# The last stage of a graph network: first norm's scale and offset folded into the next weights, the residual's addition moved between two roots on GpSimd

**Profiler page.** The page is one execution under the profiler, slowest core; times in us unless marked ns, Lnnn a source line. Parts: engine busy times, 40 slices in busy tenths (PEclk is TensorE's granted clock), DMA queues, the critical chain, the costliest instruction groups (busy, mean ns, idle before and its releaser), DMA issues. The chain is left out here.

```text
span 5111.8 us, 105381 instructions
## 1 busy us (share of the span) xinstructions
PE 3718.6 (73%) x17661; PEld 2884.9 (56%) x17661; DVE 3895.3 (76%) x10456; ACT 2523.2 (49%) x6113; POOL 3573.4 (70%) x3821
## 2 busy tenths in 40 slices
PE   5777777777778777767666667666767776663887
PEld 4555555555555555545555566556656665562665
DVE  4888888888888888876577777777777777773886
ACT  4444444444444444435455555555555555541776
POOL 3777777777777777751377777777777777762666
PEclk8889898888888888889888888898888888875999
DMA  6665555555555555555577777787777877772221
GB/s 198 198 194 174 152 157 152 153 155 157 152 151 152 153 155 153 154 155 186 177 226 231 224 227 228 225 230 222 229 229 222 231 223 227 231 208 68 68 78 46
DMA packets 1040006, 914.04 MB, mean 179 GB/s; under 512 B 147571, under 2 KB 956199, under 8 KB 1039951
## 3 DMA queue, kind: packets, MB, share of 16 engines
q0 software_dynamic: 134992, 334.41, 24.1%
q10 hardware_dynamic: 439632, 340.91, 20.3%
q1 hardware_dynamic: 465327, 238.13, 16.4%
HBM read 516.21 MB, written 396.77 MB: 179 GB/s over the span
## 5 line engine op out<-in xcount | busy, mean ns | idle before, releaser
L612 POOL DMA_INDIRECT c_x<-table_f,c_idx x1664 | 1664.4, 1000 | 558.4 <-issue 507.0
L1188 POOL DMA_INDIRECT e_qv<-table_qv,e_idx x1664 | 1574.6, 946 | 525.9 <-issue 473.8
L771 PE MATMUL c_ps_s<-c_msg,c_hot 128*128 128x256 f32 x3328 | 1009.3, 456 | 477.5 <-DVEq L721 438.0
L771 PEld LDWEIGHTS c_ps_s<-c_msg,c_hot 128*128 128x128 f32 x3328 | 701.3, 221 | 743.4 <-DVE c_out L731 587.5
L1384 PE MATMUL e_ps_o<-e_rhs,e_hot 128*128 128x144 f32 x3328 | 639.7, 330 | 423.9 <-DVE e_out L1272 267.9
L1272 DVE SCALAR_TENSOR_TENSOR e_out<-e_out,same_block,e_ps_o 128x144 f32<-128x144 f32 x1664 | 604.7, 363 | 354.3 <-DMA table_sums<-e_out 165.2
L1384 PEld LDWEIGHTS e_ps_o<-e_rhs,e_hot 128*128 128x128 f32 x3328 | 507.7, 213 | 547.3 <-DVE e_out L1272 479.3
L731 DVE SCALAR_TENSOR_TENSOR c_out<-c_out,same_block,c_ps_s 128x256 f32<-128x256 f32 x1664 | 787.7, 473 | 9.3 <-DMA table_sums<-c_out 8.7
L624 ACT ACTIVATE c_hid<-c_ps_h 128x256 f32<-128x256 f32 x416 | 159.8, 384 | 1187.8 <-PE c_ps_h L751 1138.9
L1201 ACT ACTIVATE e_apart<-column,rel 128x128 f32<-128x128 f32 x1664 | 531.4, 390 | 96.9 <-issue 53.3
L1365 PE MATMUL e_ps_k<-e_keys,e_hot_t 128*128 128x128 f32 x3328 | 547.9, 319 | 1.9 <-DMA e_keys<-table_k 1.9
(11 more groups left out here) (239 smaller groups left out, 4855.9 us busy)
## 6 DMA issues: line engine op xcount, KB each, us to landing
table_sums<-c_out ACTq DMA_DIRECT2D x416, 512.0 KB
table_sums<-e_out ACTq DMA_DIRECT2D x416, 288.0 KB
e_keys<-table_k SPq DMA_DIRECT2D x1664, 64.0 KB
c_attr<-in_attr SPq DMA_DIRECT2D x1664, 4.0 KB
c_x<-table_f,c_idx POOLq DMA_INDIRECT x1664
e_qv<-table_qv,e_idx POOLq DMA_INDIRECT x1664
table_resets<-reset SPq DMA_DIRECT2D x8, 1664.0 KB, 7.7
e_reset<-table_resets SPq DMA_DIRECT2D x104, 128.0 KB
```

Source lines behind the costliest of these rows:

```text
L612: gp.indirect_dma_start(x_src[:, u % 4, k, :], None, g.f0, bass.IndirectOffsetOnAxis(ap=idx[:, h, c:c + 1], axis=0)).then_inc(gathered[u % ...
L771: last = nc.tensor.matmul(ps_s[u % 2][k // 2][:, W0 * (k % 2):W0 * (k % 2) + W0], hot[:, u % 2, k, :], msg[:, u % 2, k, :], start=True, st ...
L1188: gp.indirect_dma_start(qv[:, h, c, :], None, g.qv, bass.IndirectOffsetOnAxis(ap=idx[:, h, c:c + 1], axis=0)).then_inc(gathered[h][q], 16)
```

**Old kernel.**

- time, median of 3: 5107.56 us (5103.58 to 5111.97)
- the profiled execution: 5113.55 us, its span 5111.8 us
- busy in the span: PE 3718.6, DVE 3895.3, ACT 2523.2, POOL 3573.4 us

**Task.**

```python
attn = out.reshape(n, C) @ Wo + bo
x1 = _layernorm(x + attn, g1, b1)
ffn = gelu(x1 @ Wf1 + bf1) @ Wf2 + bf2
x2 = _layernorm(x1 + ffn, g2, b2)
x = _layernorm(x_in + x2)      # without scale and offset
```

**Change tried.** The first norm's result stays without scale and offset. TensorE transposes it as it is; Wf1's rows are multiplied by g1 once, and bf1 gets b1 @ Wf1 added once (four small products of a weight block with the column b1). For the residual, VectorE multiplies y1 by g1 into another tile, one step later than before and between the first and the third norm's inputs, and GpSimd adds the vector bf2 + b1, made once, in place. That addition stood last in GpSimd's step and now stands between the roots of the first and of the third norm. The addition of b1 on VectorE is gone. One more small load (scale1) stands among the weights.

```diff
@@ sync @@
             sp.dma_start(vecs[:, :, :], a["vecs"].unsqueeze(0).broadcast_to([P, 6, C])).then_inc(w_in, 16)
+            sp.dma_start(scale1[:, :], a["scale1"]).then_inc(w_in, 16)
@@ gpsimd @@
-            gp.wait_ge(w_in, 80)
+            gp.wait_ge(w_in, 96)
+            gp.wait_ge(folded, 3)
...
                 root(1, i, u, -1)
                 root(0, i, u, 1)
+                c, pair, b, there = at_chunk(i, u, 0)
+                if there:
+                    until(gp, y1_g_ok, c + 1, passed)
+                    gp.tensor_tensor(y1_bf[:, b, :, :], y1_bf[:, b, :, :], vec(1), ALU.add).then_inc(y1_bf_ok, 1)
                 root(2, i, u, -1)
...
-                c, pair, b, there = at_chunk(i, u, 1)
-                if there:
-                    until(gp, y1_ok, c + 1, passed)
-                    until(gp, stats_ok[1], c - 1, passed)
-                    gp.tensor_tensor(y1_bf[:, b, :, :], y1[:, b, :, :], vec(1), ALU.add).then_inc(y1_bf_ok, 1)
@@ vector @@
-            normed = [Steps(v, norm[0], CH + 2), Steps(v, norm[1], CH + 1), Steps(v, norm[2], CH + 2)]
+            normed = [Steps(v, norm[0], CH + 1), Steps(v, norm[1], CH + 1), Steps(v, norm[2], CH + 2)]
...
-            def first_norm(i, u):
-                c, pair, b, there = at_chunk(i, u, 1)
-                if there:
-                    y1_v = y1[:, b, :, :]
-                    v.wait_ge(y1_in, c + 1)
-                    normed[0](v.tensor_tensor(y1_v, y1_v, vec(2), ALU.mult))
-                    v.tensor_tensor(y1_v, y1_v, vec(3), ALU.add).then_inc(y1_ok, 1)
+            def gain(i, u):
+                c, pair, b, there = at_chunk(i, u, 0)
+                if there:
+                    until(v, y1_in, c + 1)
+                    until(v, stats_ok[1], c - 1)
+                    v.tensor_tensor(y1_bf[:, b, :, :], y1[:, b, :, :], vec(2), ALU.mult).then_inc(y1_g_ok, 1)
 
             def step(i, u):
                 second_input(i, u)
                 joins(i, u)
                 first_input(i, u)
+                gain(i, u)
                 third_input(i, u)
                 weighs(i, u)
-                first_norm(i, u)
-            v.wait_ge(w_in, 80)
+            v.wait_ge(w_in, 96)
+            v.tensor_tensor(vecs[:, 1, :], vecs[:, 1, :], vecs[:, 3, :], ALU.add).then_inc(folded, 1)
+            v.wait_ge(offset_ok, 1)
+            v.tensor_tensor(bf1[:, :], bf1[:, :], ps_y[:, 0, 0:HID_STEPS], ALU.add).then_inc(folded, 1)
+            v.tensor_scalar(wf1[:, :], wf1[:, :], scale1[:, 0:1], None, ALU.mult).then_inc(folded, 1)
@@ scalar @@
-            act.wait_ge(w_in, 80)
+            act.wait_ge(folded, 3)
@@ tensor @@
-            pe.wait_ge(w_in, 80)
+            pe.wait_ge(w_in, 96)
+            for n in range(HID_STEPS):
+                one = nc.tensor.matmul(ps_y[:, 0, n:n + 1], wf1[:, P * n:P * n + P], scale1[:, 1:2], start=True,
+                                       stop=True)
+            one.then_inc(offset_ok, 1)
+            pe.wait_ge(folded, 3)
...
-                    pe.wait_ge(y1_ok, c + 1)
+                    pe.wait_ge(y1_in, c + 1)
```

More of the change, by code:

```diff
@@ L1547, in finish_attention @@
         vecs = sb("f_vecs", [P, 6, C])
+        scale1 = sb("f_scale1", [P, 2])
         own = sb("f_own", [P, 2, CH, W1])
@@ L1577, in finish_attention @@
         w_in = sem("f_w_in")
+        offset_ok = sem("f_offset_ok")
+        folded = sem("f_folded")
         chain_ok = [sem(f"f_chain_in{i}") for i in range(2)]
@@ L1592, in finish_attention @@
         y1_in = sem("f_y1in")
-        y1_ok = sem("f_y1ok")
+        y1_g_ok = sem("f_y1_g_ok")
         y1_bf_ok = sem("f_y1_bf_ok")
@@ L1962, in layout @@
         "vecs": np.stack([w("L1_gnn_" + k) for k in ("bo", "bf2", "g1", "b1", "g2", "b2")]),
+        "scale1": np.stack([w("L1_gnn_g1"), w("L1_gnn_b1")], axis=1),
     }
```

**Forecast.** The prediction took a loop over the other engines, through GpSimd's roots and additions and the feed-forward, as the new bound at 14.4 us a chunk: 23 x 0.6 = 14 us less, 5107.6 - 14 = 5093.6 us; predicted 5094, range 5070 to 5112.

**Outcome.** New time over old: 0.9978, so close to no change.

| | before | after |
|---|---|---|
| time, median of 13 | 5107.13 us (5100.48 to 5116.91) | 5094.49 us (5085.66 to 5110.10) |
| ratio | | 0.9978, 95% interval 0.9968 to 0.9988 |
| the profiled execution, its span | 5111.8 us | 5095.5 us |
| last stage, from its first weight load to the end | 418.4 us | 399.9 us |
| rhythm of its steady part | 15.10 us a chunk | 14.47 us a chunk |

The kernel became faster: the median fell by 12.6 us, and the ratio says 0.22%. The last stage is the better measure of the change: it begins at 4693.41 us in the profile of before and at 4695.57 us in that of after, and in the ten profiles shown here, all with the same code ahead of it, at 4683 to 4702 us. Single whole times scatter by that; the stage does not contain it.

What follows compares the result with a forecast made beforehand.

Steps and rivals of the forecast that it cites:

- VectorE sets the rhythm: Last stage, 15.01 us a chunk: VectorE loses a 0.75 us wait and the 1.80 us addition of b1, falling to 12.46 us.
- 1.1 us of the 1.80 us is a collision: VectorE's addition of b1: 1.1 us is not its own work, as it starts 0.02 us behind GpSimd's 1.27 us addition.
- The collisions return elsewhere: GpSimd's three large additions remain and will meet other VectorE operations, those of the third input or of the joins.
- The loop closes at 14.0 us: GpSimd's roots and additions through the feed-forward become the bound: 14.0 us a chunk without new collisions, about 14.8 with; 14.4 taken.
- The folding costs 2 us at the start: Start of the last stage: folding the first norm's scale and offset into the next weights costs an estimated 2 us.
- filling and draining give about 2 back: Ends of the last stage, outside some 23 steady chunks: filling and draining return about 2 us.
- The other side, 5119 us: GpSimd's late additions block joins, delay the first root: 15.4 us a chunk, about 5119 us; slower by over 0.2%: chance 0.14.

**Why the time came out as predicted, and for which reasons it did not.**

What was changed: the scale and offset of the first norm were folded into the next weights; VectorE lost its addition of b1 and multiplies by g1 a step later; GpSimd's addition of the residual's vector moved from the end of its step to between two roots. The forecast was 5094 us by a rhythm of 14.4 us a chunk; measured were 5094.49 us and 14.47 us, from 5107.13 and 15.10.

**The main cause of the faster steady part is the new place of GpSimd's addition.** With this addition moved alone, and all of VectorE's work left as before, the rhythm was 14.45 us and the kernel took 0.9968 of the time before (0.9955 to 0.9980). With VectorE's addition of b1 put back into the changed kernel, the rhythm stayed at 14.44 us and the ratio was 0.9964 (0.9951 to 0.9976). Once GpSimd's addition stands between the roots, the steady part gains nothing more from the folding that the change is named after.

The two parts are not independent, though. With b1's addition left out and nothing moved, the rhythm was 14.63 us, a gain of 0.47 us; the move alone gained 0.65 us, and both together 0.72 us. So each takes most of the same gain, and the removal is worth 0.47 us in the old order and at most 0.07 us in the new. These differences are read from the rhythm of one profile each. The whole times do not separate the kernels: with b1's addition left out alone the ratio was 0.9982 (0.9972 to 0.9991), for the change 0.9978 (0.9968 to 0.9988).

The account per chunk, from the groups of 4750 to 4990 us. "Blocked" is what VectorE's operations take over their undisturbed time while GpSimd's additions run; the waits are those for other engines and at the turn of VectorE's loop; the own work is the rhythm less the other two, with short waits of VectorE for its own results in it. The last column is the whole last stage of that profile:

| | blocked, us | waits, us | rhythm, us | own work, us | last stage, us |
|---|---|---|---|---|---|
| before | 1.4 | 0.75 | 15.10 | 12.9 | 418.4 |
| only GpSimd's addition moved | 1.5 | 0 | 14.45 | 12.9 | 402.7 |
| b1 left out, nothing moved | 1.4 | 0.95 | 14.63 | 12.3 | 406.3 |
| b1 left out, GpSimd's addition moved | 2.1 | 0 | 14.38 | 12.3 | 397.5 |
| the change | 1.9 | 0.29 | 14.47 | 12.3 | 399.9 |
| the change, b1's addition back | 1.2 | 0.31 | 14.44 | 12.9 | 399.5 |
| the change, GpSimd's addition last again | 0.1 | 4.9 | 17.15 | 12.2 | 466.0 |
| before, additions replaced by jobs that do not block | 0 | 1.6 | 14.79 | 13.2 | 410.2 |
| the change, additions replaced by jobs that do not block | 0 | 1.35 | 13.75 | 12.4 | 385.7 |
| the change, additions left out | 0 | 0.85 | 13.28 | 12.4 | 374.2 |

Before, two delays stood one behind the other at the end of VectorE's step: 0.75 us for ScalarE's first norm, then 1.1 us for GpSimd's addition of x1 + bo. With GpSimd's other addition between the roots, its blocking (1.05 us on an operation of 0.2 us) falls into the time in which VectorE would have waited for ScalarE anyway, and the addition of x1 + bo starts too late to catch the addition of b1. This gives 0.75 + 1.1 - 1.05 - 0.15 (the joins) = 0.65 us a chunk, and 15.10 - 14.45 = 0.65 us was measured. That the two delays lie over one another is read from the timeline and this account: with the addition moved alone, ScalarE's first norm was ready at 4867.09 us, and VectorE, blocked for 1.05 us on the way, reached it at 4867.50 us.

Step by step:

- *VectorE sets the rhythm; the change frees 2.55 us of it (a wait of 0.75 us and an operation of 1.80 us), and most does not come back.* VectorE's own work did fall, from 12.9 to 12.3 us. **This is the step that missed**: the forecast made the freed time the source of the gain and the new place on GpSimd a cost. In the new order the 0.69 us of the addition change the rhythm by at most 0.07 us, 14.45 against 14.38 us and 14.44 against 14.47 us; what VectorE no longer works, it stands blocked or waits. The forecast's rhythm before, 15.01 us, was one interval of an alternation between 15.0 and 15.2 us; the mean is 15.10.
- *1.1 us of the 1.80 us is a collision with GpSimd's addition.* Shown: with GpSimd's additions replaced in the kernel before, the operation took 692 ns. The Trainium skill states this rule in "SBUF — State Buffer", section "Who interferes with whom": a VectorE operation with two SBUF inputs contends with a GpSimd operation that reads SBUF, and the one that starts later is fully blocked. The trace agrees: with GpSimd's addition moved alone, an operation of the softmax differences (L1759) started 0.06 us behind that addition of 1.27 us, took 1.26 us instead of 0.2 and ended with it, while L1701, whose other input is in PSUM, took its 0.68 us. It does not agree for every GpSimd operation that reads SBUF: beside the power operation on 128x4, which takes 1.04 us, VectorE's operations with two SBUF inputs kept their 159 to 192 ns (128x32). By the same section an operation with one SBUF input is blocked if it runs in a two-port mode; the 1176 ns of the changed kernel's scalar operation L1760 (one input, 167 ns undisturbed) agree with that.
- *The collisions return elsewhere.* Right, and it was measured: 1.9 us a chunk, on the first operation of the softmax differences (1.0 us) and on three of the joins (0.9 us).
- *The loop closes at 14.0 us without collisions and at 14.8 with; 14.4 taken.* The forecast took a loop over the other engines, from GpSimd's first root through its additions and second root to the feed-forward, for the new bound. Measured were 13.75 us with GpSimd's additions replaced by jobs that do not block, and there VectorE waits 0.85 us a chunk for the feed-forward and 0.5 us for the second norm, so this loop exists and its size was near. In the changed kernel it is not the bound, so the mechanism of this step missed as well: the feed-forward ends 1.58 us before the input that uses it in the step shown, and VectorE waits for no other engine. Its 14.47 us are 12.3 us of own work, 1.9 us blocked and 0.29 us at the turn of its loop. GpSimd was also taken for busier than it is: its idle 2.78 us are the wait before one root, and over the window before it worked 167.6 of 240 us, 10.5 us a chunk and not 12.2. With the additions left out altogether the rhythm is 13.28 us.
- *The folding costs 2 us at the start; filling and draining give about 2 back.* The folding cost nothing: from the first weight load to VectorE's first operation of the chunks it was 4702.49 - 4693.41 = 9.08 us before and 4704.64 - 4695.57 = 9.07 us after, since the first chunk's loads land last in any case. Filling gives 2.0 us until the first second-norm input (41.75 to 39.75 us after the stage's start), and the four intervals outside the steady part give another 3.8 us. With GpSimd's addition moved alone the first of these stays at 41.6 us; with b1's addition left out and nothing moved it is 39.4 us, and with b1's addition put back into the changed kernel 39.5 us. So the 2 us seem to come when TensorE no longer waits behind VectorE's addition of b1, whether the addition is gone or only out of TensorE's way; this is one profile each, and was not tried by itself. The last stage in the profiles is 18.5 us shorter: 20 x 0.63 = 12.6, 3.8 and 2.0.
- *The other side, 5119 us, if GpSimd's late additions delay the first root.* It did not come. The joins did lose more, 0.9 us where it was 0.3, but GpSimd still waited for VectorE's statistics before the first root, 2.89 us in the step shown where it was 2.78. What can go wrong is another thing: with GpSimd's addition put last in the changed kernel, VectorE waited 4.9 us a chunk for its sum and the kernel took 5159.8 us. Now that the sum is made only one step before it is used, its place decides; between the roots it is early enough.

The central value fitted in part by luck: 14.4 us was taken between two sizes of a loop that does not bound the changed kernel, and the gain did not come from where it was put. The stage in the profiles also fell by 18.5 us, where the forecast had 14. The median of the whole kernel fell by 12.6 us only, and the interval of the ratio reaches to 16.3 us. A single profile can start this stage anywhere in 19 us, but that does not close the gap between medians; the median before was 5107.1 us here and 5111.8 to 5112.4 us beside the other kernels, and why it differs stays open.

**What to carry to other kernels.**

Where VectorE and GpSimd work in step, count a small operation's excess over its undisturbed time as waiting, and place GpSimd's long additions where VectorE would wait for a third engine anyway: two delays laid over one another cost one. An operation that disappears from the engine that looks full can be worth nothing if the next blocked operation takes its time: here 0.69 us of work was worth 0.47 us in the old order and at most 0.07 us in the new. Try each part of a change alone, and add the removed operation back alone. And when a result is made one step later than before, the engine that uses it has a step less of slack, so the order of the engine that makes it has to be looked at again.

**What the hardware showed that was not expected.**

- GpSimd's power operation on 128x4 takes 1.04 us, reads SBUF, and does not block VectorE in the way of the long additions: in the kernel with three such jobs a chunk more, operations of VectorE with two SBUF inputs that ran beside them took 159 to 192 ns (128x32) and 681 to 692 ns (128x512). The other way round GpSimd is delayed: the same operation took 1.35 us in the changed kernel where VectorE's L1739 ran beside it (4859.66 us).
- The jump back of VectorE's loop. In the changed kernel and in the one with b1's addition put back, VectorE's step ends in an operation that its own program waits for, and at every second chunk, as often as the loop of two chunks turns, 0.57 us pass before the next operation. In the kernels with the multiplication by g1 still at the end, for which VectorE's program does not wait, this idle time is 0.0 (with GpSimd's addition moved, with or without b1). With GpSimd's additions left out of the changed kernel it is 0.77 us (6.9 us in 9 times). That it is the loop's turn is read from the code and from this pattern; it was not tried by itself. It costs the change 0.29 us a chunk.
- TensorE's clock. The granted clock of the steady part was 0.94 to 0.97 of full speed before and 1.00 after. The lower clock did not set the rhythm before: VectorE's input that waits for the feed-forward had no idle time ahead of it there, although that product took 5.3 to 5.5 us in some chunks. The last product of the feed-forward took 3.84 us at full speed. In the changed kernel with GpSimd's additions replaced, one chunk came after 15.66 us between others of 13.3 and 14.0; there this product took 5.46 us and VectorE waited 2.33 us for it. Three stretches of this kernel, with the sums of each engine's busy time, TensorE's granted clock, and the share and rate of the DMA:

```profile
4868.00:4877.00 9.00, 7.05 (x34) 3.92 (x33) 7.32 (x28) 7.93 (x16) 7.04 (x13) 1.00 0.44 124
4877.00:4882.60 5.60, 5.47 (x34) 5.47 (x35) 2.85 (x16) 4.50 (x11) 4.52 (x9) 0.70 0.00 0
4882.60:4890.00 7.40, 7.03 (x42) 4.74 (x41) 6.63 (x25) 4.85 (x10) 2.91 (x6) 1.00 0.49 137
```

  The stretch of that product has a granted clock of 0.70, which lies between the levels of 1.2 and 2.4 GHz (0.5 and 1.0), as a mean over a stretch can; TensorE had been busy for 7.05 of the 9.00 us ahead of it at full clock. It happened once in the steady part of this kernel and cost 1.6 us. What brought it about was not tried.
